# A layer-norm, attention and gate kernel on eight cores: where the bias rows are asked for, where the last two tiles are normalized, and which slots copy the edge rows

## The chip, the cores and the metric

The kernel runs on one Trainium2 chip with 8 cores. Each core takes one sequence of the batch (1024 rows of 512 numbers, float32) and works alone. The metric is the device time of the slowest core in microseconds (us), median over runs.

## The reference

```
x  = L0_attn_x                                  # (8, 1024, 512)
xn = layernorm(x)                               # no scale, no shift
q, k, v = xn @ wq, xn @ wk, xn @ wv             # 32 query heads, 8 key and value heads, 16 wide
q, k = rope(q), rope(k)
s  = (softmax(causal(q @ k.T / 4)) @ v) @ wo
g  = silu(xn @ (weight * scale[:, None]).T + bias)
out = x + s * g
```

## The kernel before

Every engine of a core has its own instruction queue, written out in one order; semaphores tie them together. The 1024 rows are 8 tiles of 128, in two halves. A PROLOGUE normalizes tiles 0 to 3, turns them (so that TensorE can contract over them), projects, rotates, and sends query and key parts through HBM into `q_stack` and `k_stack`. Then come 96 slots z of the attention: in each, TensorE computes four score blocks (`ST`, line 943) for one key head and one key tile, ScalarE takes their exponentials (`probs`, line 1257), GpSimd masks them where the tile lies on the diagonal, and TensorE weighs the values (`PV`, line 976). Between these stand the projections and the gate (line 782), and the pieces of a pass that looks for each row's maximum, the `A` units (lines 892 and 901), whose PSUM banks VectorE reduces (line 1007). The maxima of a head go over GpSimd (`S`) to TensorE, which turns them (`M`, line 912), and from there by DMA into `q_stack`.

What the change and the argument touch:

- **Bias and gate.** `F` is the product of normalized rows with the gate's weights. `Y` (line 1087, VectorE) adds the bias rows `bias_bc` to it and empties its bank. `Y 0` waits for `bias_loaded`. `TANH` (ScalarE) and `G` (two GpSimd instructions, lines 1304 and 1307, which read and write SBUF) follow each `Y`.
- **SP's queue** asks for all inputs in order, then for the stores of the key parts, `KFIRST` (the reload of two heads, which waits for these stores), `BIAS`, and the reloads of queries and keys. Its DMA requests wait in order, each for its semaphores.
- **NORM** (line 1038, VectorE) writes a normalized tile into `xn[:, n % 2]`, from where TensorE turns it (`T n`, line 920). With two buffers, `NORM n` waits for `T n-2`. `T 4` to `T 7` stand in slot 0.
- **Banks.** Pieces share four PSUM banks; a piece may be written once the reader of the piece before it in its bank is done. The places that matter here, from the kernel's own table: `A 1,2` stands in bank 3 and `A 1,5` follows it there; `A 1,3` stands in bank 0 and `T 4` follows it; `A 1,4` and then `A 1,6` stand in bank 1, `T 6` behind them; `A 1,5` is followed by `T 5` in bank 3. TensorE's order there is: M 0, A 1,0, F 3, A 1,1, 1,2, 1,3, F 3, A 1,4, 1,5, ST(0,0), T 4, A 1,6, ST(0,1), T 5, ST(0,2), A 1,7, T 6, ST(0,3), A 1,8, T 7, ST(1,0).
- **SPLIT 2,1** (line 616, GpSimd) makes the last part of a query tile; it reads and writes SBUF. GpSimd's order there is S 0, G 1 (two instructions), SPLIT 2,1, G 2 (two).
- **KEDGE** (line 1215, ScalarE) copies the rows that carry the causal edge into `k_stack` for one or two key heads; heads 8 to 15 get theirs in slots.

Of the kernel before, what the change touches and what calls it, by code (L numbers as in the profile page):

```python
# [29 lines left out]
P = 128  # L30
BANK = 512
HD = 16
KV, R = 8, 4
NC = D // P
NT = S // P
# [104 lines left out]
def a_units(s):  # L140
    return [("A", s, i) for i in range(len(UNITS[s]))]
# [5 lines left out]
EARLY_A = 6  # L147
# [95 lines left out]
SLOTS = [slot_ops(z) for z in range(NZ)]  # L243
# [127 lines left out]
    SP_SIDE[STORE_SLOT[3] + 3 + 8 * half].append(("KLATE", half))  # L371


K_SPREAD = [0, 2, 4, 6] + list(range(KV, 2 * KV))
for g, z in zip(range(KV, 2 * KV), (5, 6, 7, 10, 11, 13, 14, 15)):
    ACT_SIDE[z].append(("KEDGE", g, 1))
SPLITS = {s: 4 + s // KV for s in range(STEPS)}
SPLIT_BASE = {s: sum(SPLITS[j] for j in range(s)) for s in range(STEPS)}

# [1 line left out]
def build(nc, x, wqk, wv, wo, wf, wscale, wbias, rope_q, rope_k, edge_q, edge_k, out):  # L381
    with ExitStack() as ctx:
# [118 lines left out]
        def bank_of(piece):  # L501
            b = BANK_OF[piece]
            return pp[:, b, :] if b < BANKS else st[:, b - BANKS, :]

        def sums_of(g):

# [216 lines left out]
        @block.sync  # L723
        def _(sp):
            def side(name):
                transfer(sp, name)

            def load_tile(tile):
                sp.dma_start(w_qk[:, tile, :, :], wqk[tile]).then_inc(w_qk_loaded[tile], 16)


            load_x(sp, 0)
            load_x(sp, 1)
            load_tile(0)
            load_x(sp, 2)
            load_tile(1)
            load_x(sp, 3)
            sp.dma_start(w_v[:, :, :], wv.rearrange("(p c) n -> p c n", c=NC)).then_inc(wv_loaded, 16)
            load_x(sp, HT)
            load_x(sp, HT + 1)  # L740
            sp.dma_start(cos_sin[:, :, :], rope_q[0]).then_inc(table_loaded[0], 16)
            load_tile(4)
            sp.dma_start(cos_sin_k[:, :, :], rope_k[0]).then_inc(table_loaded[1], 16)
            load_x(sp, HT + 2)
            load_x(sp, HT + 3)
            load_tile(2)
            load_tile(3)
            sp.dma_start(w_f[:, :, :], wf.rearrange("(p c) n -> p c n", c=NC)).then_inc(wf_loaded, 16)
            sp.dma_start(scale_bc[:, :], wscale.rearrange("(a n) -> a n", a=1).to_broadcast([P, D])).then_inc(
                wf_loaded, 16)  # L750

            for name in ([("STORE", 0, 0), ("STORE", 0, 1), ("STORE", 0, 2), ("KFIRST", 0, (2,)),
                          ("KFIRST", 0, (1,)), ("KFIRST", 0, (0,)), ("BIAS", 0), ("QLOAD", 1),
                          ("KLOAD", 0), ("QLOAD", 2), ("MLOAD", 0), ("QLOAD", 3),
                          ("STORE", 2, 0), ("STORE", 2, 1), ("STORE", 2, 2), ("TABLE", 1), ("QEDGE", 4), ("QLOAD", 4)]):
                side(name)

            for z in range(NZ):
                for name in SP_SIDE[z]:
                    side(name)  # L760
            for t in OUT_ORDER[::2]:
                side(("OUT", t))
            sp.wait_ge(out_stored, 16 * NT)

        @block.tensor
        def _(pe):
# [90 lines left out]
            def small(op):  # L857
# [5 lines left out]
                if kind == "A":  # L863
                    hf, g = divmod(n, KV)
                    block, count, width, first, edge = UNITS[n][op[2]]
                    if op[2] == 0:

                        pe.wait_ge(k_first, 48)
                        if n >= FIRST_HEADS:
                            pe.wait_ge(k_loaded, 48)  # L870
                        if hf:

                            pe.wait_ge(k_late[g // HT], 48)
                        pe.wait_ge(k_edge_spread, K_SPREAD.index(n - n % 2 if n < KV else n) + 1)
                        pe.wait_ge(q_loaded[n % QBUF], 48 * (n // QBUF + 1))
                        if n % QBUF < Q_SPREAD:
                            pe.wait_ge(q_edge_spread[n % QBUF], 1)
                        else:
                            pe.wait_ge(q_edge_loaded[n % QBUF], 16)
                        if n >= QBUF:  # L880
                            pe.wait_ge(q_cleared[n % QBUF], 16 * (n // QBUF))
# [33 lines left out]
                else:  # L915
# [1 line left out]
                    pe.wait_ge(normed, n + 1)  # L917
                    streamed[:] = [max(streamed)] * len(streamed)
                    for c in range(NC):
                        mm = nc.tensor.transpose(pp[:, bank, c * P:(c + 1) * P], xn[:, n % 2, c::NC], ident[:, :])  # L920
                    mm.then_inc(turned if op in TURNED else sa_full, 1)

            def scores(z, h):
# [73 lines left out]
        def _(dve):  # L997
# [22 lines left out]
            def side(name):  # L1020
# [12 lines left out]
                elif kind == "NORM":  # L1033

                    dve.wait_ge(rstd_done, n + 1)
                    if n >= 2:
                        wait_turned(dve, ("T", n - 2))
                    nc.vector.tensor_scalar(xn[:, n % 2, :], x_t[:, n, :], mean_var[:, n, 0:1], rstd[:, n:n + 1],
                                            ALU.subtract, ALU.mult).then_inc(normed, 1)
                elif kind == "SCALE":  # L1040
                    if n == 0:
# [99 lines left out]
                side(name)  # L1141
            run(a_units(0)[:Y1_AT], [("Y", 0)])
            run(a_units(0)[Y1_AT:], [("Y", 1)])
            run(a_units(1)[:EARLY_A], [("Y", 2)])
            side(("Y", 3))
            for z in range(NZ):
                first = [("NORM", 6), ("NORM", 7)] if z == 0 else []

                run(SLOTS[z], sorted(first + DVE_SIDE[z], key=lambda n: n[0] not in ("Y", "W", "WP", "TURN")))
            for name in DVE_SIDE[NZ]:  # L1150
                side(name)
            for g in range(len(GROUPS)):
# [285 lines left out]
```

## Time and profile before

| | |
|---|---|
| median of 3 runs | 319.24 us (319.06 to 319.24) |
| the profiled execution | 318.76 us |
| its slowest core, core 1 | 316.7 us from first to last instruction |
| the other cores | 312.4 to 316.4 us |
| TensorE busy on core 1 | 302.3 us, 95% |
| VectorE, ScalarE, GpSimd busy | 238.7, 208.5, 132.4 us |
| granted TensorE clock, mean by core | 0.996 to 1.000 |

The median is the time of whole executions; the 316.7 us are the instructions of one core of one of them, so 2.06 us of that execution lie around its span. "Busy" counts instructions that overlap once. Idle time of an engine that nobody waits for costs nothing.

### The profile page before, as it was taken

Reading aid. Unit: us, or ns where it says so; the run is one execution under the profiler, and the core shown is the slowest. Engines: PE = TensorE matmul, PEld = TensorE weight load, DVE = VectorE, ACT = ScalarE, POOL = GpSimd, SP = SyncE. Lnnn points to the kernel's source line nnn. Section 1 sums busy time; section 2 is a strip of 40 time slices with the busy share of each in tenths; the row PEclk is TensorE's granted clock in tenths of the full one; section 3 lists DMA queues with packets and bytes.
Section 4 is the critical chain, followed back from the end, with each engine's and each line's share of the span. In section 5 each row is a group of like instructions: output and inputs, shape, how many; then the busy total and the mean of one; then the engine's idle time right before and its main releaser. Section 6 shows DMA issues by size and latency. Waiting matters only on the chain.

```text
span 316.7 us, 13895 instructions; the slowest of 8 cores (312.4 to 316.7 us)
## 1 busy us (share of the span) xinstructions
PE 302.3 (95%) x6063; PEld 180.9 (57%) x6063; DVE 238.7 (75%) x439; ACT 208.5 (66%) x451; POOL 132.4 (42%) x205
## 2 busy tenths in 40 slices
PE   7999998899999999999999999999999999999994
PEld 6956334476556765555657455556555555644560
DVE  3688678457998758888998867869999999920245
ACT  2153667556678748656686674766878887898950
POOL 5203878247567786435514133124122221212333
PEclk9999999999999999999999999999999999999998
DMA  7986663842133320830302004004020110000003
GB/s 167 319 286 146 121 137 94 160 96 55 50 61 96 92 73 24 192 95 5 85 4 55 2 4 121 4 3 120 5 55 2 29 31 7 2 4 2 3 2 132
DMA packets 16482, 23.30 MB, mean 74 GB/s; under 512 B 5230, under 2 KB 10278, under 8 KB 16294
## 3 DMA queue, kind: packets, MB, share of 16 engines
q1 hardware_dynamic: 15078, 20.64, 26.1%
q10 hardware_dynamic: 1344, 1.77, 1.8%
q8 instruction: 48, 0.79, 1.0%
q14 instruction: 12, 0.10, 0.1%
HBM read 16.18 MB, written 6.03 MB: 70 GB/s over the span
## 4 chain that ended last, share of the span: by engine, by line
PE 78%; DVE 9%; DMA 4%; ACT 4%; issue 3%; SPq 1%; POOL 1%; DVEq 0%; ACTq 0%; POOLq 0%
PE st L943 19%; PE pp L782 17%; PE o_ps L976 17%; PE pp L892 14%; DVE mp L1007 6%; ACT probs L1257 2%; PE pp L788 2%; PE pp L829 2%; PE pp L901 2%; DMA bias_bc<-bias 2%; DMA k_parts<-parts 2%; PE o_ps L986 1%; PE pp L920 1%; DVE y_f L1087 1%; PE pp L971 1%
## 5 line engine op out<-in xcount | busy, mean ns | idle before, releaser
L1257 ACT ACTIVATE probs<-st 128x512 f32<-128x512 f32 (+3 forms) x384 | 167.9, 492 | 65.4 <-PE st L943 63.0
L1007 DVE TENSOR_REDUCE mp<-pp 128x1 f32<-128x512 f32 (+10 forms) x297 | 172.3, 625 | 37.6 <-PE pp L901 25.9
L943 PE MATMUL st<-q_stack,k_stack 99*32 99x512 bf16 (+15 forms) x1536 | 131.6, 312 | 0.9 <-ACT probs L1257 0.6
L892 PE MATMUL pp<-k_stack,q_stack 96*32 96x512 bf16 (+15 forms) x1432 | 114.1, 312 | 1.9 <-DVE mp L1007 1.4
L1345 POOL TENSOR_SCALAR_AFFINE_SELECT probs<-probs 128x512 f32<-128x512 f32 x64 | 40.9, 638 | 104.1 <-ACT probs L1257 104.1
L976 PE MATMUL o_ps<-probs,v_ones 128*32 128x512 f32 (+3 forms) x704 | 78.3, 483 | 1.6 <-issue 1.6
L943 PEld LDWEIGHTS st<-q_stack,k_stack 99*32 99x32 bf16 x1536 | 56.4, 96 | 38.4 <-ACT probs L1257 15.9
L892 PEld LDWEIGHTS pp<-k_stack,q_stack 96*32 96x32 bf16 x1432 | 51.1, 95 | 40.0 <-issue 18.4
L901 PE MATMUL pp<-k_stack,q_stack 128*32 128x32 bf16 (+1 forms) x980 | 48.2, 186 | 0.7 <-issue 0.6
L901 PEld LDWEIGHTS pp<-k_stack,q_stack 128*32 128x32 bf16 x980 | 33.6, 97 | 14.9 <-issue 10.5
L782 PE MATMUL pp<-w_f,xn_T 128*32 128x512 f32 x256 | 33.5, 594 | 1.3 <-DVE y_f L1087 1.1
L782 PE MATMUL pp<-w_o,a_T 128*32 128x512 f32 x248 | 33.0, 592 | 0.0
L976 PEld LDWEIGHTS o_ps<-probs,v_ones 128*32 128x32 f32 x704 | 24.7, 109 | 8.2 <-issue 3.4
L1058 DVE STREAM_TRANSPOSE xn<-o_ps 128x512 f32<-128x512 f32 (+1 forms) x16 | 11.1, 691 | 17.3 <-PE o_ps L976 14.6
L782 PE MATMUL pp<-xn_T,w_qk 128*32 128x512 f32 x128 | 17.5, 593 | 0.0
L788 PE MATMUL pp<-xn_T,w_qk 128*128 128x128 f32 (+1 forms) x80 | 15.1, 342 | 0.2 <-ACT xn_T L1227 0.2
L1282 POOL CAST m_parts<-m_both 128x16 bf16<-128x16 f32 x8 | 1.6, 196 | 32.6 <-DVE m_both L1012 32.6
L1204 ACT CAST parts<-ev 128x1024 bf16<-128x1024 f32 (+1 forms) x12 | 10.6, 900 | 5.0 <-DVE ev L608 3.1
L788 PEld LDWEIGHTS pp<-xn_T,w_qk 128*128 128x128 f32 x80 | 10.5, 192 | 4.1 <-issue 3.8
L1227 ACT COPY xn_T<-pp 128x512 f32<-128x512 f32 x7 | 4.1, 584 | 10.8 <-PE pp L920 10.6
L782 PEld LDWEIGHTS pp<-w_o,a_T 128*32 128x32 f32 x248 | 9.1, 110 | 3.5 <-issue 1.8
L782 PEld LDWEIGHTS pp<-w_f,xn_T 128*32 128x32 f32 x256 | 7.5, 110 | 6.0 <-issue 3.0
(90 smaller groups left out, 267.8 us busy)
## 6 DMA issues: line engine op xcount, KB each, us to landing
q_stack<-q_parts SPq DMA_DIRECT2D x15, 192.0 KB, 3.9
q_parts<-parts SPq DMA_DIRECT2D x9, 256.0 KB, 4.4
x_t<-x SPq DMA_DIRECT2D x8, 256.0 KB, 6.8
q_stack<-q_parts SPq DMA_DIRECT2D x15, 128.0 KB, 3.7
out<-x_t SPq DMA_DIRECT2D x6, 256.0 KB, 2.3
w_qk<-wqk SPq DMA_DIRECT2D x5, 256.0 KB, 8.6
cos_sin<-rope_q SPq DMA_DIRECT2D x2, 512.0 KB, 7.0
w_f<-wf SPq DMA_DIRECT2D x1, 1024.0 KB, 12.2
```

What stands on the lines that cost most here:

```text
L782: mm = nc.tensor.matmul(to[rows, :], stationary[:, rows], moving, start=start, stop=stop)
L788: return nc.tensor.matmul(to, stationary, moving, start=start, stop=stop)
L829: mm = nc.tensor.matmul(pp[half * KROWS + j:half * KROWS + j + STRIP, bank, e * KCOLS:(e + 1) * KCOLS], w_qk[:, 4, i, e * KROWS + j:e * KR ...
L892: mm = nc.tensor.matmul(to[rows, 0:own], q_stack[0:DATA_ROWS, n % QBUF, mine], k_stack[0:DATA_ROWS, first // HALF, g, start:start + own], ...
L901: mm = nc.tensor.matmul(to[rows, own:width], q_stack[:, n % QBUF, mine], k_stack[:, first // HALF, g, None, last:last + STRIP].to_broadcas ...
L943: mm = nc.tensor.matmul(st[rows, unit % ST_BANKS, a[j]:b[j]], k_stack[0:ROWS, kt // HT, s % KV, keys_of_strip(kt, j)], q_stack[0:ROWS, s % ...
L976: mm = nc.tensor.matmul(o_ps[32 * h:32 * h + 32, first:first + n], v_ones[:, kt, s % KV, :], probs[:, z % PBUF, h, 0:n], start=(kt == 0), ...
L1007: nc.vector.tensor_reduce(mp[:, n % 2, 0 if edge else 1, block:block + count], got[:, 0:count * width].rearrange("p (b k) -> p b k", b=cou ...
L1058: nc.vector.transpose(o_t[:, n % 2, cols], sums_of(group(name))[:, cols]).then_inc(o_turned, 1)
L1204: nc.scalar.copy(parts[:, n % 2, part, :, cols], ev[:, n % 2, :, cols]).then_inc(part_copied[n], 1)
L1257: nc.scalar.activation(probs[:, z % PBUF, h, 0:n], st[:, unit % ST_BANKS, 0:n], ACT.Exp).then_inc(exp_done, 1)
L1345: nc.gpsimd.affine_select(out=probs[:, z % PBUF, :, own], in_=probs[:, z % PBUF, :, own], pattern=[[0, R], [-key, P]], compare_op=ALU.is_g ...
```

## The change

Three edits. The bias rows are asked for right behind `scale_bc`, ahead of the first stores on SP. Tiles 6 and 7 are normalized into `a_T[:, 0]` and `a_T[:, 1]`, which nothing uses before slot 13, so that they wait for no turn, and their two NORMs move on VectorE from slot 0 to places behind `Y 2`, among the reductions of `A 1`. The edge copies of heads 9 and 10 become one instruction in slot 6, and those of 11 and 12 one in slot 7; slots 10 and 11 lose theirs, and the table of counts that TensorE waits for follows.

```
-K_SPREAD = [0, 2, 4, 6] + list(range(KV, 2 * KV))
-for g, z in zip(range(KV, 2 * KV), (5, 6, 7, 10, 11, 13, 14, 15)):
-    ACT_SIDE[z].append(("KEDGE", g, 1))
+K_SPREAD = {g: n for n, heads in enumerate(((0, 1), (2, 3), (4, 5), (6, 7), (8,), (9, 10), (11, 12), (13,), (14,), (15,)))
+            for g in heads}
+for g, count, z in ((8, 1, 5), (9, 2, 6), (11, 2, 7), (13, 1, 13), (14, 1, 14), (15, 1, 15)):
+    ACT_SIDE[z].append(("KEDGE", g, count))
...
+        def normal(t):
+
+            return xn[:, t % 2, :] if t < NT - 2 else a_T[:, t % 2, :]
...
-            for name in ([("STORE", 0, 0), ("STORE", 0, 1), ("STORE", 0, 2), ("KFIRST", 0, (2,)),
-                          ("KFIRST", 0, (1,)), ("KFIRST", 0, (0,)), ("BIAS", 0), ("QLOAD", 1),
+            for name in ([("BIAS", 0), ("STORE", 0, 0), ("STORE", 0, 1), ("STORE", 0, 2), ("KFIRST", 0, (2,)),
+                          ("KFIRST", 0, (1,)), ("KFIRST", 0, (0,)), ("QLOAD", 1),
...
-                        mm = nc.tensor.transpose(pp[:, bank, c * P:(c + 1) * P], xn[:, n % 2, c::NC], ident[:, :])
+                        mm = nc.tensor.transpose(pp[:, bank, c * P:(c + 1) * P], normal(n)[:, c::NC], ident[:, :])
...
-                    if n >= 2:
+                    if 2 <= n < NT - 2:
                         wait_turned(dve, ("T", n - 2))
...
-            run(a_units(1)[:EARLY_A], [("Y", 2)])
+            run(a_units(1)[:EARLY_A], [("Y", 2), ("NORM", 6), ("NORM", 7)])
             side(("Y", 3))
             for z in range(NZ):
-                first = [("NORM", 6), ("NORM", 7)] if z == 0 else []
-
-                run(SLOTS[z], sorted(first + DVE_SIDE[z], key=lambda n: n[0] not in ("Y", "W", "WP", "TURN")))
+                run(SLOTS[z], sorted(DVE_SIDE[z], key=lambda n: n[0] not in ("Y", "W", "WP", "TURN")))
```

VectorE's queue at the end of the prologue and the start of slot 0, before the change, from A 1,0 (128x4) on; line 1087 is Y 2 and Y 3, line 1038 is NORM 6 and NORM 7:

```order
L1007 TENSOR_REDUCE mp<-pp 128x4
L1087 TENSOR_TENSOR y_f<-pp,bias_bc 128x512
L1007 TENSOR_REDUCE mp<-pp 128x1 x4
L1007 TENSOR_REDUCE mp<-pp 128x2
L1087 TENSOR_TENSOR y_f<-pp,bias_bc 128x512
L1007 TENSOR_REDUCE mp<-pp 128x1
L1038 TENSOR_SCALAR xn<-x_t,mean_var,rstd 128x512
L1007 TENSOR_REDUCE mp<-pp 128x1
L1038 TENSOR_SCALAR xn<-x_t,mean_var,rstd 128x512
L1007 TENSOR_REDUCE mp<-pp 128x2
```

The same place of the changed kernel, whose lines are numbered 5 higher:

```order
L1012 TENSOR_REDUCE mp<-pp 128x4
L1092 TENSOR_TENSOR y_f<-pp,bias_bc 128x512
L1012 TENSOR_REDUCE mp<-pp 128x1
L1043 TENSOR_SCALAR a_T<-x_t,mean_var,rstd 128x512
L1012 TENSOR_REDUCE mp<-pp 128x1
L1043 TENSOR_SCALAR a_T<-x_t,mean_var,rstd 128x512
L1012 TENSOR_REDUCE mp<-pp 128x1 x2
L1012 TENSOR_REDUCE mp<-pp 128x2
L1092 TENSOR_TENSOR y_f<-pp,bias_bc 128x512
L1012 TENSOR_REDUCE mp<-pp 128x1 x2
```

The two NORMs now stand ahead of the reductions of A 1,2 and A 1,3, where they stood behind those of A 1,6 and A 1,7.

SP's queue before the change, from the gate's weights to the first reload of queries:

```order
L748 DMA w_f<-wf 128x2048
L749 DMA scale_bc<-scale 128x512
L644 DMA k_parts<-parts 64x2x256 x6
L659 DMA k_stack<-k_parts 16x1024
L659 DMA k_stack<-k_parts 32x1x1024
L659 DMA k_stack<-k_parts 48x1x1024
L699 DMA bias_bc<-bias 128x512
L678 DMA q_stack<-q_parts 48x1x2048
```

And of the changed kernel:

```order
L753 DMA w_f<-wf 128x2048
L754 DMA scale_bc<-scale 128x512
L704 DMA bias_bc<-bias 128x512
L649 DMA k_parts<-parts 64x2x256 x6
L664 DMA k_stack<-k_parts 16x1024
L664 DMA k_stack<-k_parts 32x1x1024
L664 DMA k_stack<-k_parts 48x1x1024
L683 DMA q_stack<-q_parts 48x1x2048
```

The bias request stands nine requests earlier; what stood behind it follows the key reloads directly.

## Rows read from the trace of the kernel before

**Rows 1.** The page, busy time by engine: busy us (share of span) xinstructions.

```profile
PE 302.3 (95%) x6063; PEld 180.9 (57%) x6063; DVE 238.7 (75%) x439; ACT 208.5 (66%) x451; POOL 132.4 (42%) x205
```

**Rows 2.** Span and mean granted clock by core.

```profile
core 1: 316.7 us, clock 0.996
core 2: 312.4 us, clock 1.000
```

**Rows 3.** Core 1, chain that ended last: start us, us, what.

```profile
33.00 6.36 DMA bias_bc<-bias
```

**Rows 4.** Core 1, timeline of VectorE: start us, us, instruction, idle before and releaser.

```profile
39.38 0.69 DVE L1087 TENSOR_TENSOR y_f<-pp,bias_bc 128x512 f32<-128x512 f32 x1 [2.10 <-DMA bias_bc<-bias]
```

**Rows 5.** Core 1, timeline of TensorE: idle 1.12, M 0, idle 0.61, ST(1,0), idle 1.47.

```profile
40.13 1.06 PE L782 MATMUL pp<-w_f,xn_T 128*32 128x512 f32 x8 [1.12 <-DVE y_f L1087]
...
46.90 0.23 PE L912 MATMUL pp<-ident,m_parts 128*32 128x128 bf16 x2 [0.21 <-POOL m_parts L1288]
...
48.11 0.19 PE L901 MATMUL pp<-k_stack,q_stack 128*32 128x64 bf16 x1 [0.61 <-issue]
...
56.28 0.29 PE L943 MATMUL st<-q_stack,k_stack 99*32 99x160 bf16 x4
...
62.26 0.63 PE L976 MATMUL o_ps<-probs,v_ones 128*32 128x512 f32 x3 [1.47 <-issue]
```

**Rows 6.** Core 2, timeline of TensorE: M 0, A 1,5, T 4, ST(1,0).

```profile
45.59 0.23 PE L912 MATMUL pp<-ident,m_parts 128*32 128x128 bf16 x2 [0.23 <-POOL m_parts L1288]
...
48.91 0.25 PE L892 MATMUL pp<-k_stack,q_stack 96*32 96x192 bf16 x4
...
49.46 0.76 PE L920 MATMUL pp<-ident,xn 128*128 128x128 f32 x4
...
54.04 0.29 PE L943 MATMUL st<-q_stack,k_stack 99*32 99x160 bf16 x4
```

**Rows 7.** Core 1, scale_bc by tile: request ns and start us, then landing.

```profile
L749 SPq DMA_DIRECT2D scale_bc<-scale x1: 696/696/696, 10.3 to 10.3; - x1
...
DMA to landing us min/median/max: 13.5/13.5/13.5
```

**Rows 8.** Core 1, NORM 4 on VectorE.

```profile
33.04 1.93 DVE L1038 TENSOR_SCALAR xn<-x_t,mean_var,rstd 128x512 f32<-128x512 f32 x1
```

**Rows 9.** Core 1, GpSimd: beside NORM 4; second instruction of G 2, unhindered.

```profile
32.31 2.38 POOL L567 TENSOR_TENSOR ev<-ev,cos_sin 128x1024 f32<-128x1024 f32 x1
...
52.73 1.27 POOL L1307 TENSOR_TENSOR gate<-gate,y_f 128x512 f32<-128x512 f32 x1
```

**Rows 10.** Core 2, VectorE: Y 2, five reductions, NORM 6, NORM 7.

```profile
46.93 0.68 DVE L1087 TENSOR_TENSOR y_f<-pp,bias_bc 128x512 f32<-128x512 f32 x1
47.53 2.70 DVE L1007 TENSOR_REDUCE mp<-pp 128x1 f32<-128x512 f32 x5
...
51.27 0.54 DVE L1038 TENSOR_SCALAR xn<-x_t,mean_var,rstd 128x512 f32<-128x512 f32 x1
...
52.40 0.84 DVE L1038 TENSOR_SCALAR xn<-x_t,mean_var,rstd 128x512 f32<-128x512 f32 x1
```

**Rows 11.** Core 2, GpSimd: SPLIT 2,1 and the second instruction of G 2.

```profile
47.99 2.14 POOL L616 TENSOR_TENSOR parts<-ev,parts 128x1024 bf16<-128x1024 f32 x1
...
51.44 1.52 POOL L1307 TENSOR_TENSOR gate<-gate,y_f 128x512 f32<-128x512 f32 x1
```

**Rows 12.** Core 1, ScalarE: a two-head edge copy, slots 7 and 8, copy of slot 10.

```profile
50.41 1.04 ACT L1215 COPY k_stack<-edges 32x1024 bf16<-32x1024 bf16 x1
...
79.38 0.59 ACT L1257 ACTIVATE probs<-st 128x128 f32<-128x128 f32 x2 [0.72 <-PE st L943]
...
83.23 1.08 ACT L1257 ACTIVATE probs<-st 128x512 f32<-128x512 f32 x2 [0.51 <-PE st L943]
...
92.23 0.61 ACT L1215 COPY k_stack<-edges 32x512 bf16<-32x512 bf16 x1
```

**Rows 13.** Core 1, TensorE in slot 11.

```profile
93.20 0.24 PE L943 MATMUL st<-q_stack,k_stack 99*32 99x32 bf16 x4 [0.40 <-ACT probs L1257]
```

More of the change, by code:

```diff
@@ L873, in small @@
                             pe.wait_ge(k_late[g // HT], 48)
-                        pe.wait_ge(k_edge_spread, K_SPREAD.index(n - n % 2 if n < KV else n) + 1)
+                        pe.wait_ge(k_edge_spread, K_SPREAD[n] + 1)
                         pe.wait_ge(q_loaded[n % QBUF], 48 * (n // QBUF + 1))
@@ L1035, in side @@
                     dve.wait_ge(rstd_done, n + 1)
-                    if n >= 2:
+                    if 2 <= n < NT - 2:
                         wait_turned(dve, ("T", n - 2))
-                    nc.vector.tensor_scalar(xn[:, n % 2, :], x_t[:, n, :], mean_var[:, n, 0:1], rstd[:, n:n + 1],
+                    nc.vector.tensor_scalar(normal(n), x_t[:, n, :], mean_var[:, n, 0:1], rstd[:, n:n + 1],
                                             ALU.subtract, ALU.mult).then_inc(normed, 1)
```

## The prediction

> **What bounds the kernel now.** I read the page first: TensorE is busy 302.3 us of the 316.7 us span [rows 1], so the time falls only where one of its idle stretches goes, and grows by every new one. Then the cores: the slowest, core 1, needs 316.7 us and core 2 only 312.4 us for the same instructions [rows 2]. The metric is the slowest core, so I asked what sets these two apart. The chain that ended last runs on core 1 through the bias transfer, asked for at 33.00 and landed 6.36 us later, at 39.36 [rows 3]. VectorE's timeline shows the other side: Y 0 begins at 39.38 after 2.10 us idle for that DMA [rows 4]. TensorE's timeline shows what it costs: F 2 needs the bank that Y 0 empties and starts at 40.13 after 1.12 us idle [rows 5]. M 0, the first thing behind all of A 0, follows at 46.90 on core 1 [rows 5] and at 45.59 on core 2, where the bias had landed in time [rows 6]. The next mark is ST(1,0), behind the last turn T 7: 56.28 on core 1, 54.04 on core 2 [rows 5, 6]. So of the 4.3 us between the two cores 1.31 arise before M 0, a further 0.93 before ST(1,0) (9.38 against 8.45 us from M 0), and 1.47 is one stretch at 60.79 to 62.26 in which core 1 waits for nothing that the profile shows (releaser "issue") [rows 5].
>
> **The bias request.** It is now issued right behind scale_bc, which was asked for at 10.3 and took 13.5 us to land, so it landed at 23.8 [rows 7]. The bias has the same size (128 x 512, each row the same 2 KB). Even if it queues a full second transfer of 6.36 us behind it, it is there by 31, and Y 0 wants it only at about 37.2. Nothing stands on SP between these requests and the first store, which waits for ScalarE. The 6.36 us leave the stretch in which the key and query reloads run, and their requests come 0.9 us earlier; I count that at nothing, because TensorE is covered there by the chunks of F. Core 1 should then follow core 2's timeline to M 0: **-1.31 us** (46.90 to 45.59) [rows 5, 6]. The bounds are -1.12, the idle stretch alone [rows 5], and -1.4.
>
> **The two NORMs.** First what one costs. Alone it takes 0.54 us (NORM 6 of core 2) [rows 10]. But NORM 4 took 1.93 us, from 33.04 to 34.97, while a GpSimd tensor_tensor ran from 32.31 to 34.69 [rows 8, 9]: it finished 0.28 us after that instruction's end. The reverse shows on core 2: NORM 6 was under way (51.27 to 51.81) when G 2's second instruction began at 51.44, and that took 1.52 us [rows 10, 11], against 1.27 for the same instruction on core 1 [rows 9]. These look like operations that exclude each other, the later one waiting for the end of the earlier.
>
> The Trainium skill says this as a rule ("SBUF — State Buffer", section "SBUF: two separate sides"): VectorE and GpSimd share a pair of ports under an exclusive lock that the first holds for its whole instruction. By that rule any GpSimd instruction holds a NORM up, so the NORM's price would be its wait and not 0.54 us, which speaks against this edit; the rows agree for the one pair of kinds above, and none shows a NORM beside line 616.
>
> Now the new place, on core 2's times, which all cores approach once the bias is early. Y 2 starts at 46.93, A 1,1 is reduced from 47.53, and the five reductions A 1,1 to 1,5 take 2.70 us for 512, 288, 480, 320 and 512 columns, 1.28 ns a column [rows 10]. With some overlap A 1,1 takes 0.6, so NORM 6 is next at 48.1 to 48.2. SPLIT 2,1 began at 47.99 and ends at 50.13 [rows 11]. NORM 6 therefore ends at 50.13 + 0.28 = 50.4. A 1,2 is reduced until 50.8. NORM 7 then meets G 2's first instruction, which stands between 50.13 and 51.44 [rows 11], and ends at about 51.7. A 1,3 takes 0.6, until 52.3. Who waits: A 1,5 on TensorE stood at 48.91 and needs A 1,2's bank, so it starts at 50.8 (1.9 us idle); T 4 stood at 49.46 and needs A 1,3's bank, so it starts at 52.35 [rows 6]. From T 4 to ST(1,0) core 2 takes 4.58 us, of which about 0.45 was waiting for NORM 6 and 7, the second of which ended at 53.24, 0.8 us ahead of ST(1,0) [rows 6, 10]; the last 0.66 of that is T 7 itself, so it had waited. These waits are gone, and A 1,6 is reduced (Y 3 ahead of it) by 54.4, in time for T 6 at 54.6. So ST(1,0) comes at 52.35 + 4.1 = 56.45, which is 10.86 us after M 0, against 8.45 on core 2 and 9.38 on core 1. Core 1's 0.61 us "issue" stretch at 48.11 [rows 5] falls inside the new wait: SPLIT 2,1 ends at the same time whether NORM 6 comes at 48.2 or 48.8. So for core 1: 10.86 - 9.38 = **+1.48 us**, for core 2 +2.4. Bounds: if SPLIT 2,1 does not hold NORM 6, the two cost their 0.54 each and the 0.45 comes back, so M 0 to ST(1,0) is about 8.6 us and core 1 gains 0.8; if each wait ends 0.25 us later (the 1.52 against 1.27 of G 2) and the 0.61 is not covered, core 1 loses 2.6.
>
> **The edge copies.** In slots 10 and 11 a copy of 0.61 us stands right ahead of an exponential (it starts at 92.23) [rows 12], and TensorE idles 0.40 us for that exponential [rows 13]. Both copies leave: **-0.40 us**, at most -1.2 (two copies), at least 0 should the next wait stand right behind. In slots 6 and 7 a copy grows from 0.61 to 1.04 [rows 12]: +0.43 each, covered by ScalarE's idle 0.72 and 0.51 us there [rows 12]. Uncovered these would cost 0.9.
>
> **The sum.** On core 1: -1.31 + 1.48 - 0.40 = -0.23 us. The profiled execution took 318.76 us, 2.06 above its span, and would take 318.5. It lies 0.48 under the median of the runs, so against that I forecast 319.24 - 0.23 = **319.0 us**. The other cores: core 2 rises from 312.4 by 2.4 - 0.4 to 314.4 and does not reach core 1. A difference of 0.2%, 0.64 us, is about what a measurement of this kernel can tell from none.
>
> **Rivals.**
> 1. *The "issue" stretches shrink* (chance 0.2). The 1.47 us at 62.26 [rows 5] are none of the edits' aim. For: core 2 has none there, and the DMA requests that hang on M 0 now run 1.3 us earlier while TensorE's work does not, so whatever it fetches has more time. Against: the change removes none of these transfers. Then core 1 ends 0.5 to 1.47 us lower: 317.5 to 318.5.
> 2. *SPLIT 2,1 does not hold NORM 6, or NORM 6 gets in first* (0.18). The margin is only 48.1 against 47.99 on core 2 [rows 10, 11]. Without any hold the sum is -1.31 - 0.8 - 0.4 = -2.5: 316.7. If NORM 6 slips ahead, NORM 7 is held in its place, A 1,3 is reduced by 51.3 and not 52.3, ST(1,0) gains 1.0: 318.0.
> 3. *NORM 7 misses its gap* (0.13), the case on the slower side. If A 1,2's reduction ends after 51.44 instead of 50.8, G 2's second instruction is first, and NORM 7 ends at about 51.44 + 1.27 + 0.28 = 53.0, 1.3 us later; so does T 4. The sum becomes +1.1: 320.3. It decides from 0.6 us of extra delay of VectorE against GpSimd.
> 4. *The bias is not in the way of anything* (0.02): then only the other terms count, +1.1, 320.3. The idle stretch with the DMA as its releaser speaks against it.
>
> **How the numbers follow.** The forecast with all holds as worked out, 318.6 to 319.7, has 0.47. The range for 8 in 10 reaches into rivals 1 and 2 below and towards 3 above: 317.3 to 320.1; it leaves out the case without any hold and the worst of rival 3. Faster than 318.6: rivals 1 and 2 and a little of the forecast's own spread, 0.42; within 0.2%: 0.43; slower than 319.9: 0.15.
>
> **What would show it.** Right: no idle for the bias, Y 0 at 37.2 and M 0 near 45.6 on every core; NORM 6 about 2.2 us and NORM 7 about 0.9 us long, each ending just behind a GpSimd instruction; TensorE idle about 1.9 us at A 1,5 and 1 us at T 4; ST(1,0) near 56.4; no idle at 93.2. Wrong: NORMs of 0.54 us, with ST(1,0) near 54, which would make it 316.7; or a copy in slot 6 or 7 with TensorE idle for the exponential behind it.

## The result: 1.6% slower, and the profile after

The changed kernel took 323.84 us, the median of 4 runs (323.78 to 325.83), against 319.24 before: a ratio of 1.0161 with a 95% interval of 1.0113 to 1.0209. The forecast was 319.0 with a range of 317.3 to 320.1. Now and then the cores of one die or both run a whole execution at a lower clock and it takes several per cent longer (one of the kernel before: 334.77 us); the medians of the experiments count every execution, the ratios with their intervals leave those out. The profiled execution took 323.78 us. Its cores, where before showed 316.7 us at most [rows 2]:

```profile
core 1: 319.0 us, clock 0.985
core 2: 315.7 us, clock 0.997
...
core 6: 321.6 us, clock 0.980
```

The slowest core is now core 6. In the other three runs too the slowest core had a clock of 0.979 or 0.980, while no core before was under 0.996 in its profiled execution. So two things are to be found: what is late, and why the clock fell.

**What is late first.** The chain that ended last, on core 6 (start, us, what), now runs through stores and reloads of the query parts, and not through the bias [rows 3]:

```profile
21.56 7.19 DMA q_parts<-parts
...
28.77 0.65 ACTq L683
...
29.55 4.91 DMA q_parts<-parts
...
34.48 4.46 DMA q_stack<-q_parts
...
39.18 0.24 PE st L906 x2
```

The first store of a query part was asked for at 21.56 and landed 7.19 us later; on the same core before, it was asked for at 21.40 and landed 2.9 us later. ScalarE's queue holds the first reload (QLOAD 0, at 28.77) until then, and the last store stands behind it: 29.55. It lands at 34.46, the last reload of QLOAD 0 is asked for at 34.48, and A 0,0 starts at 39.18. The same core before, first ScalarE's requests, then SyncE's ("x2" and "x3" are requests put together, and the time is that from the first to the end of the last):

```profile
26.76 0.64 ACTq L678 DMA_DIRECT2D q_stack<-q_parts  x1
...
27.58 0.58 ACTq L644 DMA_DIRECT2D q_parts<-parts  x1
...
29.71 3.34 ACTq L678 DMA_DIRECT2D q_stack<-q_parts  x2
```

```profile
33.09 1.21 SPq L699 DMA_DIRECT2D bias_bc<-bias  x1
34.35 1.79 SPq L678 DMA_DIRECT2D q_stack<-q_parts  x3
```

and after:

```profile
30.11 4.73 ACTq L683 DMA_DIRECT2D q_stack<-q_parts  x2
...
31.68 3.11 SPq L683 DMA_DIRECT2D q_stack<-q_parts  x3
```

Before, the last reload of QLOAD 0 was asked for by 33.05, ahead of SyncE's QLOAD 1 at 34.35, and the bias request stood between them. After, QLOAD 1's requests (from 31.68) come ahead of it. The early bias transfer itself was asked for at 10.8 on core 6 and landed only 16.1 us later, at 26.9, when the first query store had long been asked for. The stretch from 24 to 26 us of core 6 shows the engines still busy. The last two columns are the busy share of the 16 DMA engines and GB/s, before:

```profile
24.00:26.00 2.00, 2.00 (x7) 0.80 (x5) 1.32 (x3) 1.27 (x2) 0.00 (x0) 1.00 0.31 64
```

after:

```profile
24.00:26.00 2.00, 2.00 (x6) 0.81 (x5) 1.31 (x3) 0.88 (x3) 0.00 (x0) 1.00 0.85 152
```

Six of the eight cores wait ahead of A 0,0, for 0.59 to 3.24 us; before, one did, for 0.15. The four cores whose bias landed latest (26.4 to 26.9 us) are those with the latest first store (6.7 to 7.2 us to its landing); on the other four the bias landed at 24.7 to 25.6 and the store took 5.2 to 5.8.

**TensorE on core 6**, from that wait on, with the marks of [rows 5, 6]:

```profile
39.18 0.26 PE L906 MATMUL st<-k_stack,q_stack 128*32 128x128 bf16 x4 [2.52 <-DMA q_stack<-q_parts]
...
50.30 0.23 PE L917 MATMUL pp<-ident,m_parts 128*32 128x128 bf16 x2 [0.21 <-POOL m_parts L1291]
...
55.53 0.27 PE L897 MATMUL pp<-k_stack,q_stack 96*32 96x192 bf16 x4 [1.74 <-DVE mp L1012]
...
57.13 1.13 PE L925 MATMUL pp<-ident,xn 128*128 128x128 f32 x4 [0.98 <-DVE mp L1012]
...
63.64 0.29 PE L948 MATMUL st<-q_stack,k_stack 99*32 99x160 bf16 x4
```

M 0 is at 50.30, where core 1 before had it at 46.90, and ST(1,0) at 63.64, where core 1 before had it at 56.28 [rows 5]. A turn (T 4) takes 1.13 us here and 0.75 on core 2. The granted clock says why; it is the third number from the right in these stretches of core 6:

```profile
38.00:40.00 2.00, 0.82 (x32) 0.61 (x36) 0.18 (x1) 2.00 (x2) 1.67 (x3) 0.82 0.95 204
40.00:42.00 2.00, 2.00 (x26) 0.73 (x22) 1.13 (x3) 1.05 (x3) 0.15 (x1) 0.50 0.97 140
...
56.00:58.00 2.00, 1.02 (x8) 0.73 (x4) 2.00 (x5) 0.60 (x1) 1.56 (x2) 0.58 0.58 114
58.00:60.00 2.00, 2.00 (x18) 1.02 (x16) 1.30 (x3) 1.18 (x2) 0.00 (x0) 0.50 0.95 334
```

It is at 0.50, the 1.2 GHz level, behind each of the two idle places: first behind 2.52 us idle, then behind 1.74 and 0.98 us with little between. Before, it was 1.00 in these stretches on all cores.

**The NORMs on core 2**, whose reloads came in time (VectorE, then GpSimd, then TensorE), against [rows 6, 10, 11]:

```profile
47.66 0.68 DVE L1012 TENSOR_REDUCE mp<-pp 128x1 f32<-128x512 f32 x1
48.26 2.27 DVE L1043 TENSOR_SCALAR a_T<-x_t,mean_var,rstd 128x512 f32<-128x512 f32 x1
...
50.81 1.12 DVE L1043 TENSOR_SCALAR a_T<-x_t,mean_var,rstd 128x512 f32<-128x512 f32 x1
```

```profile
48.11 2.13 POOL L621 TENSOR_TENSOR parts<-ev,parts 128x1024 bf16<-128x1024 f32 x1
50.20 1.45 POOL L1307 TENSOR_TENSOR gate<-gate,y_f 128x512 f32<-128x512 f32 x1
```

```profile
50.94 0.27 PE L897 MATMUL pp<-k_stack,q_stack 96*32 96x192 bf16 x4 [1.74 <-DVE mp L1012]
...
52.55 0.75 PE L925 MATMUL pp<-ident,xn 128*128 128x128 f32 x4 [0.98 <-DVE mp L1012]
...
56.78 0.29 PE L948 MATMUL st<-q_stack,k_stack 99*32 99x160 bf16 x4
```

This is the forecast's picture: NORM 6 is held until 50.53, 0.29 us behind SPLIT 2,1.

### The profile page after: what moved, and what is told of

Its sections match the earlier page's. It is cut to its first block, busy times and chain, and to the rows that moved or that the text cites. A ratio compares the mean times of both kernels' runs of the same rounds, so it can differ in the third digit from the quotient of the medians.

```text
span 321.6 us, 13891 instructions; the slowest of 8 cores (315.7 to 321.6 us)
## 1 busy us (share of the span) xinstructions
PE 305.1 (95%) x6063; PEld 180.7 (56%) x6063; DVE 240.1 (75%) x439; ACT 208.1 (65%) x449; POOL 131.8 (41%) x205
## 4 chain that ended last, share of the span: by engine, by line
PE 78%; DVE 9%; DMA 7%; ACT 2%; issue 2%; SPq 1%; POOL 0%; DVEq 0%; ACTq 0%
PE pp L787 19%; PE st L948 19%; PE o_ps L981 17%; PE pp L897 15%; DVE mp L1012 4%; DMA q_parts<-parts 4%; DMA x_t<-x 2%; PE pp L906 2%; ACT probs L1260 2%; PE pp L925 1%; DMA q_stack<-q_parts 1%; PE pp L834 1%; PE pp L976 1%; DVE a_T L1043 1%; PE pp L793 1%
## 5 line engine op out<-in xcount | busy, mean ns | idle before, releaser
L981 PE MATMUL o_ps<-probs,v_ones 128*32 128x512 f32 (+3 forms) x704 | 77.3, 483 | 0.0
L906 PE MATMUL pp<-k_stack,q_stack 128*32 128x32 bf16 (+1 forms) x980 | 47.5, 187 | 0.1
L906 PEld LDWEIGHTS pp<-k_stack,q_stack 128*32 128x32 bf16 x980 | 33.2, 97 | 15.2 <-issue 10.8
L787 PE MATMUL pp<-w_f,xn_T 128*32 128x512 f32 x256 | 34.7, 613 | 0.2 <-DVE mp L1012 0.2
L787 PE MATMUL pp<-xn_T,w_qk 128*32 128x512 f32 x128 | 18.3, 594 | 0.0
L535 POOL TENSOR_TENSOR a_pair<-xn,r_sum 128x256 f32<-128x256 f32 x15 | 9.3, 619 | 3.9 <-DVE r_sum L1070 3.9
```

Source lines behind the costliest of these rows:

```text
L535: queue.tensor_tensor(blocks(a_pair[:, pair % 2, :], cols)[:, :, side * HD:(side + 1) * HD], blocks(o_t[:, n % 2, :], cols)[:, :, 0:HD], r ...
L787: mm = nc.tensor.matmul(to[rows, :], stationary[:, rows], moving, start=start, stop=stop)
L906: mm = nc.tensor.matmul(to[rows, own:width], q_stack[:, n % QBUF, mine], k_stack[:, first // HALF, g, None, last:last + STRIP].to_broadcas ...
L981: mm = nc.tensor.matmul(o_ps[32 * h:32 * h + 32, first:first + n], v_ones[:, kt, s % KV, :], probs[:, z % PBUF, h, 0:n], start=(kt == 0), ...
```

## The experiments

Two theories stood against each other at the start. **A**: the loss is the waits themselves (late reloads, held NORMs). **B**: a good part of it is TensorE's clock behind them. And the three edits had to be told apart. Five chips were used, one for each batch; a kernel is compared only with the kernel before on its own chip, which took 319.11 us (median) on the first of them, then 324.59, 336.86, 318.81 and 318.93.

### The three edits alone, and small matmuls in the gaps

The early bias alone:

```diff
-            for name in ([("STORE", 0, 0), ("STORE", 0, 1), ("STORE", 0, 2), ("KFIRST", 0, (2,)),
-                          ("KFIRST", 0, (1,)), ("KFIRST", 0, (0,)), ("BIAS", 0), ("QLOAD", 1),
+            for name in ([("BIAS", 0), ("STORE", 0, 0), ("STORE", 0, 1), ("STORE", 0, 2), ("KFIRST", 0, (2,)),
+                          ("KFIRST", 0, (1,)), ("KFIRST", 0, (0,)), ("QLOAD", 1),
```

> Only the bias request is moved. Theory A (early bias crowds the transfers ahead of the key and query reloads): the first store of query parts on ScalarE's queue lands some 2 us later on part of the cores, A 0,0 starts 1 to 3 us late there with a DMA as its releaser, and the kernel is no faster: 319 to 322 us. Rival B (the NORM edit alone made the changed kernel slow): A 0,0 starts near 36.1 on every core, M 0 near 45.6, and the time falls by about 1.3 us to 317.9.

It took 319.0 us, 0.9998 [0.9972, 1.0024]: no gain, where the prediction's term was -1.31 us, 0.4%. No core waits for the bias any more, but six of the eight wait ahead of A 0,0, for 0.34 to 3.52 us; the longest, core 6, then a stretch of it at the lower clock:

```profile
40.20 0.30 PE L901 MATMUL st<-k_stack,q_stack 128*32 128x128 bf16 x4 [3.52 <-DMA q_stack<-q_parts]
```

```profile
40.00:42.00 2.00, 1.79 (x36) 0.83 (x40) 1.12 (x2) 0.00 (x0) 0.00 (x0) 0.53 0.95 163
```

Core 6 had the second longest span, 316.9 us; core 3, with 2.95 us of that wait and a clock of 0.72 from 38 to 42 us, the longest, 317.8. Cores 4 and 5 had no such wait and needed 312.4 and 313.8. So the transfer's new place takes one wait from some cores and puts another on others, and the slowest core decides.

The first query store tells the same in the profiled executions on all chips whose clock was up. With the bias first it landed 4.3 to 7.5 us after its request (40 cores of five kernels, median 6.0); with the bias at its old place after 2.3 to 5.2 us (40 cores of five kernels, median 3.8). That store is late on all cores; only on some is the reload behind it then late for A 0,0.

The NORMs and their buffer alone (`normal(n)` and the two lists of the change):

> Only the two NORMs are moved, into the other buffer and behind Y 2. Theory A (held by GpSimd, TensorE idles 1.7 and 1.0 us, and TensorE's granted clock then falls to half for some 6 us on part of the cores): about 1.5 to 2.4 us for the wait and up to 3 us for the clock, 321 to 323 us. Rival B (the wait alone, no clock): 320.5 to 321. Rival C (only the bias edit hurts): 319.2.

321.07 us, 1.0056 [1.0033, 1.0078]. Every core waits 0.98 us at T 4 and 0.58 to 1.75 us at A 1,5. The longest span, 321.5 us, is that of core 0, which met both that wait and the old one for the bias, each with the lower clock behind it (TensorE's rows, then the clock):

```profile
41.35 1.07 PE L786 MATMUL pp<-w_f,xn_T 128*32 128x512 f32 x8 [2.16 <-DVE y_f L1091]
...
54.95 0.27 PE L896 MATMUL pp<-k_stack,q_stack 96*32 96x192 bf16 x4 [1.75 <-DVE mp L1011]
```

```profile
42.00:44.00 2.00, 2.00 (x28) 0.65 (x24) 1.82 (x4) 1.98 (x2) 1.88 (x2) 0.62 1.06 207
...
58.00:60.00 2.00, 2.00 (x24) 1.05 (x20) 0.72 (x2) 1.21 (x3) 0.00 (x0) 0.50 1.00 311
```

The edge copies alone:

> Only the edge copies are moved. Theory A: TensorE's idle 0.40 us in slot 11 goes, 318.8 us. Rival B: the next wait takes its place, 319.2. Rival C: the longer copies in slots 6 and 7 delay an exponential that TensorE waits for, 319.7 to 320.

318.47 us, 0.9964 [0.9950, 0.9978]: the only edit that gains (by the two medians it is 0.64 us, 0.2%). The kernel with the NORMs alone, with small matmuls on a bank nobody reads:

```diff
-WARM = {("T", 0): 38, ("C", ("E", 0, 0), 0): 9}
+WARM = {("T", 0): 38, ("C", ("E", 0, 0), 0): 9, ("A", 1, 5): 30, ("T", 4): 18}
```

> As the kernel with only the NORMs moved, but 30 small matmuls (128 columns, bf16, into the bank of sums that is not in use yet) stand ahead of A 1,5 and 18 ahead of T 4, where TensorE otherwise idles 1.7 and 1.0 us. Theory A (the idle stretch costs twice, the second time by the clock): the granted clock stays at 1.00 from 50 to 62 us on all cores and the time is 1.5 to 3 us below that kernel, 320 to 321. Rival B (the clock falls for another reason, or costs nothing): same time as that kernel, within 0.3 us.

320.23 us, 1.0011 [0.9988, 1.0035]: 0.45% less than the same kernel without them. In the profiled execution the clock was 1.00 on all eight cores from 34 to 68 us; without them it fell on five.

### Where the bias transfer may stand

On the next chip (before: 324.59 us, 11 runs) the clock of many cores was at 0.81 from about 34 to 50 us in every kernel, the one before too. No ratio with an interval could be formed, so the differences of time in this batch decide nothing; the rows still show who waits for what. The early bias with a second, useless copy of the same transfer at the old place (Y 3 then waits for the copy too):

```diff
+            elif kind == "AGAIN":
+                eng.dma_start(gate[:, NT - 1, :], wbias.rearrange("(a n) -> a n", a=1).to_broadcast([P, D])).then_inc(
+                    bias_loaded, 16)
...
-            for name in ([("STORE", 0, 0), ("STORE", 0, 1), ("STORE", 0, 2), ("KFIRST", 0, (2,)),
-                          ("KFIRST", 0, (1,)), ("KFIRST", 0, (0,)), ("BIAS", 0), ("QLOAD", 1),
+            for name in ([("BIAS", 0), ("STORE", 0, 0), ("STORE", 0, 1), ("STORE", 0, 2), ("KFIRST", 0, (2,)),
+                          ("KFIRST", 0, (1,)), ("KFIRST", 0, (0,)), ("AGAIN", 0), ("QLOAD", 1),
...
```

> The bias rows are asked for early, and a second, useless copy of them (into a buffer that is written only later) goes out at the old place, between the key and the first query reload, so that the requests behind it come no earlier than before. Theory A (the early transfer delays the first query store): A 0,0 still starts 1 to 3 us late on part of the cores, as with the early bias alone. Rival B (the reloads of later heads, asked for 1 to 2 us sooner, crowd out those of head 0): A 0,0 starts near 36.1 on all cores, and the time falls below 318.5.

324.07 us (5 runs), 0.16% under before. The transfer at its old place, which holds QLOAD 1 back, does not keep the wait away: core 1 had 2.85 us of it. The bias behind the first three stores and ahead of the key reloads:

```diff
-            for name in ([("STORE", 0, 0), ("STORE", 0, 1), ("STORE", 0, 2), ("KFIRST", 0, (2,)),
-                          ("KFIRST", 0, (1,)), ("KFIRST", 0, (0,)), ("BIAS", 0), ("QLOAD", 1),
+            for name in ([("STORE", 0, 0), ("STORE", 0, 1), ("STORE", 0, 2), ("BIAS", 0), ("KFIRST", 0, (2,)),
+                          ("KFIRST", 0, (1,)), ("KFIRST", 0, (0,)), ("QLOAD", 1),
```

> The bias rows are asked for behind the key stores and ahead of the key reloads, where SP otherwise waits for the stores to land, at about 28 us. Theory A: the first query store is as before, the bias lands by 35, so neither Y 0 nor A 0,0 waits: 318.0 us. Rival B (any 256 KB more between 28 and 33 us delay the key and query reloads): A 0,0 starts 0.5 to 1.5 us late, 319 or more.

323.27 us (6 runs), 0.41% under; waits ahead of A 0,0 on two cores, 0.54 and 2.44 us. The buffer alone, the NORMs where they were:

> NORM 6 and 7 write into the unused buffer and wait for no turn, but stay in their old places in slot 0. Theory A (the place among GpSimd's long instructions is what costs): NORM 6 takes 0.5 to 1.6 us, no idle at A 1,5, clock 1.00, time within 0.3 us of before. Rival B (the other buffer costs by itself): NORMs over 2 us and a time like that of the kernel with both, 321 us.

323.75 us (6 runs), 0.26% under. No core waits 0.4 us or more at A 1,5, and NORM 6 took 0.54 us on core 0 and 1.58 on core 2: the buffer by itself does not bring the long hold. What it costs in time this batch cannot show. The kernel after, once more:

> The changed kernel itself, beside the others on one chip. Theory A (the late reloads and the held NORMs add up on the same core, each with its stretch of half clock): 321 to 324 us, above the sum of the parts measured alone (0, +1.9 and -0.6 us). Rival B (the parts just add): 320.4.

327.32 us (8 runs), 0.84% over before, without an interval.

### The whole beside its parts

The first batch for this is of little use: most cores of that chip had a granted clock near 0.91 over the whole run, whatever the kernel, which covers what a short stretch at 0.50 does. The after kernel with small matmuls ahead of A 0,0 as well:

```diff
+WARM = {("T", 0): 38, ("C", ("E", 0, 0), 0): 9, ("A", 0, 0): 24, ("A", 1, 5): 30, ("T", 4): 18}
```

> The kernel after, once more, so that it stands beside its parts on one chip. If the three edits' costs add, it lies where the parts measured alone put it: 0.0% for the bias, +0.56% for the NORMs, -0.36% for the edge copies, so +0.2%, 319.9 us where the kernel before takes 319.2. If the late first unit of A 0 and the held NORMs make each other worse (two stretches at the lower clock on one core, which each had only one alone), it is +1.2 to +1.7%, 323 to 324.7 us, with the slowest core one that shows a granted clock of about 0.98 over its span and an idle stretch of 1 us or more ahead of A 0,0.

> The kernel after, with small matmuls on a bank that nobody reads, which compute nothing that is used: 24 ahead of A 0,0, 30 ahead of A 1,5 and 18 ahead of T 4, so that TensorE is not idle in the three waits. The waits themselves stay (A 0,0 starts at 38 to 40 us on most cores, A 1,5 near 51). If the clock is what the waits cost beyond their own length, it is 1.00 from 34 to 68 us on all cores, and the time falls by about 0.6 to 1.1% against the kernel after, 2 to 3.5 us. If the cost is the waits themselves, it stays within 0.2% of the kernel after, or 0.2 to 0.4% above it on cores whose reloads come in time, since 24 small matmuls take 1.5 us (30 took 1.85).

> The kernel after with the two NORMs back in their old place and buffer: the early bias and the edge copies alone. If costs add: 0.0 - 0.36 = -0.36%, 318.1 us where before takes 319.2, and the kernel after would be 0.56% above it. If the NORMs' hold is what makes the early bias cost something (the one idle stretch comes 12 us behind the other), this kernel is still at -0.2 to -0.4% and the kernel after 1.2% or more above it. If instead the early bias costs by itself more than its own run showed, this kernel is at +0.3% or more.

> The kernel after with the bias request back in its old place: the NORMs and the edge copies alone. If costs add: +0.56 - 0.36 = +0.2%, 319.9 us where before takes 319.2. A 0,0 starts near 36.3 on all cores without a wait; A 1,5 and T 4 wait 1.7 and 1.0 us on cores whose bias landed in time, less on the others. If the kernel after is 1% or more above this one on this chip, the early bias costs that 1% in the company of the NORMs, though it cost nothing alone.

Against before (336.86 us): after 339.76 us (+0.86%, without an interval), with small matmuls 1.0116 [1.0080, 1.0151], bias and edges 1.0020 [0.9987, 1.0053], NORMs and edges 1.0087 [1.0049, 1.0125]. Where the clock is down anyway, no gain from the small matmuls is seen, and the two kernels with the NORM edit that have an interval still lie above before.

The same four on another chip (before: 318.81 us):

> The kernel after, beside its parts on one chip. On the cores at a full clock of the chip before, its core spans had a mean of 317.3 us against 315.4 for the kernel before. Expected: +0.7 to +1.6% against before, mean of the core spans 2 to 3 us higher, slowest cores at 321 to 322 us with a granted clock of about 0.98 over their span.

> The kernel after with 24, 30 and 18 small matmuls ahead of A 0,0, A 1,5 and T 4, which compute nothing that is used. If the lower clock behind the idle stretches is most of the loss: 1.00 on every core from 34 to 68 us, slowest core at 318 to 319 us, 0.7 to 1.1% below the kernel after and 0 to 0.5% above before. If the waits themselves are the loss: within 0.2% of the kernel after.

> Early bias and edge copies, the NORMs in their old place. If the NORM edit carries the whole loss: -0.2 to -0.4% against before, and no core with a clock below 0.99 over its span. If the early bias is part of the loss: +0.2% or more.

> NORMs and edge copies, the bias at its old place. If the NORM edit carries the whole loss, it lies within 0.3% of the kernel after, +0.5 to +1.2% against before. If the early bias adds to it only in company with the NORMs, the kernel after is 0.6% or more above it.

| kernel | median us | against before, 95% | mean core span us |
|---|---|---|---|
| before | 318.81 | | 314.60 |
| after | 322.67 | 1.0102 [1.0073, 1.0131] | 317.04 |
| after, small matmuls | 320.34 | 1.0046 [1.0027, 1.0065] | 316.48 |
| bias and edges | 319.12 | 1.0011 [0.9985, 1.0037] | 314.22 |
| NORMs and edges | 321.94 | 1.0073 [1.0045, 1.0102] | 316.93 |

The last column is the mean over all cores of all runs of that kernel whose clock over the span was above 0.97 (36 to 188 spans).

So the NORM edit carries the loss: with it the kernel is 0.9% slower than without (1.0102 against 1.0011). The bias edit in its company adds 0.3% (1.0102 against 1.0073), which is within the two intervals' widths; beside the edge copies alone it takes their gain away (1.0011, between the two values expected). About half of the loss is the clock: 0.56% comes back with the small matmuls, though 24 of them delay A 0,0 to 37.2 to 38.1 us on seven cores. "Half" is rough, as each of the two ratios is uncertain by 0.2 to 0.3%; for the NORMs alone, on the first chip, it was 0.45 of 0.56%.

The other executions bear the clock out. In all 26 with the NORM edit that the ratios on full-clock chips use (after here and at first, NORMs alone, NORMs and edges), one to six cores had a clock under 0.99 over their span; in the 21 with small matmuls, and in the 67 of the kernel before, none had.

The profiled execution of the kernel after in this batch shows the clock's price by itself. Cores:

```profile
core 0: 314.7 us, clock 0.999
core 1: 317.1 us, clock 0.980
...
core 6: 320.6 us, clock 0.982
```

TensorE of core 0 and of core 1:

```profile
51.03 0.27 PE L897 MATMUL pp<-k_stack,q_stack 96*32 96x192 bf16 x4 [1.74 <-DVE mp L1012]
52.64 0.75 PE L925 MATMUL pp<-ident,xn 128*128 128x128 f32 x4 [0.98 <-DVE mp L1012]
```

```profile
50.98 0.27 PE L897 MATMUL pp<-k_stack,q_stack 96*32 96x192 bf16 x4 [1.69 <-DVE mp L1012]
52.58 1.13 PE L925 MATMUL pp<-ident,xn 128*128 128x128 f32 x4 [0.98 <-DVE mp L1012]
```

Both start A 0,0 at 36.3 without a wait and stand at T 4 within 0.06 us of each other; only core 1's clock falls (0.51 from 52 us, then 0.50 to 62), and it ends 2.4 us later. Cores 0, 2 and 3 (314.5 to 314.7 us, clock 0.999 to 1.000) are what the forecast said of an undisturbed core, 314.4. Core 6 has a reload 2.69 us late, the lower clock behind it, the held NORMs and the lower clock again: 320.6. With small matmuls in the gaps, core 6 of the same batch had a clock of 1.00 throughout:

```profile
56.00:58.00 2.00, 2.00 (x31) 1.27 (x30) 1.58 (x4) 1.72 (x4) 0.00 (x0) 1.00 1.00 269
```

and the slowest core needed 317.1 us. Theory B holds for roughly half, A for the rest.

### Two other placements

On a fifth chip (before: 318.93 us). The NORMs some 3.8 us earlier, behind A 0's last reduction, with the bias behind the first three stores, the buffer and the edge copies:

```diff
             run(a_units(0)[Y1_AT:], [("Y", 1)])
-            run(a_units(1)[:EARLY_A], [("Y", 2), ("NORM", 6), ("NORM", 7)])
+            for name in [("NORM", 6), ("NORM", 7)]:
+                side(name)
+            run(a_units(1)[:EARLY_A], [("Y", 2)])
```

> NORM 6 and 7 right behind A 0's last reduction (VectorE idles 2.0 us there on core 2), with the turned-output buffer; bias behind the first three stores and edge copies as in the kernel after. If the hold by the 2.14 us GpSimd instruction is what they cost at their new place: both take 0.5 to 0.8 us here, A 1,5 and T 4 do not wait, no clock below 1.00 behind 50 us, and the time is 0.5 to 1.0% below that of the kernel after's neighbours with the NORM edit, -0.4 to +0.1% against before. The other theory, that any NORM ahead of the small GpSimd instructions of M 0 delays M 0: M 0 comes 0.5 to 1.1 us later behind the last unit of A 0, and the time is +0.1 to +0.4% against before.

320.17 us, 1.0031 [1.0005, 1.0057]. Core 2, VectorE, GpSimd and TensorE:

```profile
44.51 1.00 DVE L1043 TENSOR_SCALAR a_T<-x_t,mean_var,rstd 128x512 f32<-128x512 f32 x2
```

```profile
44.65 0.45 POOL L1287 CAST m_parts<-mp 128x16 bf16<-128x16 f32 x1 [0.78 <-DVE mp L1012]
45.18 0.40 POOL L1289 TENSOR_TENSOR m_rest<-mp,m_parts 128x16 f32<-128x16 f32 x1
45.64 0.20 POOL L1291 CAST m_parts<-m_rest 128x16 bf16<-128x16 f32 x1
```

```profile
46.28 0.23 PE L917 MATMUL pp<-ident,m_parts 128*32 128x128 bf16 x2 [0.65 <-POOL m_parts L1293]
```

Here the two NORMs take 1.00 us together, against 2.27 and 1.12 apart, and A 1,5 and T 4 no longer wait 0.45 us or more on any core: it was the place beside a 2.13 us GpSimd instruction that cost. Each theory of the expectation had a part right. The first had the rows of the NORMs; the second the time and its reason: two of the four small GpSimd instructions of M 0 take 0.45 and 0.40 instead of 0.20 and 0.22, and M 0 waits 0.65 instead of 0.23 [rows 6], which is 0.4 us and less than the 0.5 to 1.1 expected. Beside that, with the bias in this place, seven cores wait ahead of A 0,0, three of them for 3.04 to 3.56 us. The bias in the middle and the edge copies alone:

> Bias behind the first three stores and ahead of the key reloads, edge copies as in the kernel after, NORMs in their old place. If the early bias costs by its transfer standing ahead of the first stores: A 0,0 waits at most 1 us on most cores, -0.4 to -0.7% against before. If any place ahead of the reloads delays them as much: -0.3 to +0.2%, as the kernel with the bias first and the same edge copies.

320.82 us, 1.0065 [1.0039, 1.0090]: the worst miss of the expectations. The chain of core 3 shows why:

```profile
27.90 6.88 DMA q_parts<-parts
...
34.80 5.19 DMA q_stack<-q_parts
```

Its bias request, at 28.23, runs beside the last store of the query parts, which was asked for at 27.90 and lands only 6.88 us later. A 0,0 waits 3.69 us there, and 1.79, 3.22 and 3.05 on three more cores; cores without this wait needed 311.9 to 313.9 us, those with over 3 us of it 317.2 to 317.4. Over the 16 cores of these last two kernels the split is clean: the last store took 6.4 to 7.2 us on the seven cores that wait 1.79 us or more, and 4.9 to 5.4 on the nine others, while the first store took 2.4 to 4.0 on all. So here the transfer delays the store beside it, as the early one delayed the first. Why it hits only cores 3, 5, 7 and, in one of the two, 1 is open. The kernel with the NORMs in the gap has the same bias place and edge copies and is no slower (1.0031), so in the gap the NORMs cost nothing that can be measured here. Of all versions with an interval only the edge copies alone have one that lies below 1.

## Why the prediction was wrong

- **The bias request** is the first step that failed: "I count that at nothing, because TensorE is covered there by the chunks of F". It stands in the sum at 0. The wait for the bias did go, and Y 0 began at 37.34 on core 2, as forecast for 37.2. But the transfer lands as late as 26.9 us and leaves the DMA engines busy (0.85 against 0.31 from 24 to 26 us), the first query store lands after 7.19 us instead of 2.9, and since ScalarE's queue is in order, its late landing holds the first reload, the last store and, with them, the two other reloads. The cover ends with A 0,0, which was only 0.7 us behind the last landing before (32.7 + 2.9 = 35.6 against 36.35 on core 6). Core 6 of after started A 0,0 at 39.18, 3.1 us behind the 36.10 of core 1 before. A second effect, QLOAD 1 asked for ahead of the last part of QLOAD 0, is seen in the rows, but not proved to matter: with the useless copy at the old place one core still waited 2.85 us. The bias edit was to bring 0.4%; alone it brought nothing (0.9998), which is the size rival 4 named, but not its reason: that wait was real and went.
- **The NORMs**: the mechanism and its sizes came as worked out (M 0 to ST(1,0) 11.06 us on core 2 against 10.86; NORM 6 2.27 against 2.2, NORM 7 1.12 against 0.9; the idle 1.74 and 0.98 against 1.9 and 1). By the rule of the Trainium skill ("SBUF — State Buffer", section "SBUF: two separate sides") GpSimd and a VectorE operation in a two-port mode, or with two SBUF inputs, hold the shared ports for a whole instruction, and the later one waits. The traces of after and of the placement in the gap agree, in both directions (0.29 us between the ends; 0.45 for a 0.20 us cast). The prediction left the rule's condition on VectorE's mode out; which mode a NORM runs in no trace here shows. In time, though, the edit was to cost 1.48 us, 0.46%, and cost 0.9% beside the other two; the next step accounts for about 0.56% of that.
- **What the sum lacked** is the clock, the second step that failed: the new waits of 1.9 and 1 us stand in it at their length alone, and 1.2 GHz behind them at nothing. Core 6 is at the lower level for about 3.4 us between 38 and 44 us and 6.8 us between 56 and 64 us, by the clocks of the 2 us stretches. From A 0,0 to M 0 it needs 11.12 us and core 2 before 9.49 (1.6 more); from M 0 to ST(1,0) 13.34 against the 10.86 forecast (2.5 more). With the 3.1 us of the late start that is 7.2 us at ST(1,0): 63.64 against 56.45.
- **The edge copies**: no idle is left at the two copies' slots, so the 0.40 went as forecast. Alone they brought 0.36% by the ratio, 1.15 us, near the bound of 1.2, and 0.64 us by the medians; the trace shows only the 0.40, and whether there is more, and where from, stays open. Beside the early bias no gain is seen (1.0011).
- **Rival 1** held on core 6, which has no 1.47 us "issue" stretch. Behind ST(1,0) it needs 258.0 us and core 1 before 260.4, 2.5 less: 0.40 (which the forecast had) and 1.47 of it are named, 0.6 are not. So the 7.2 us shrink by 2.1, and 5.1 is what core 6 (321.6) stands above the forecast of 316.5. Nothing shows that the edits did it: core 2 of the same execution has such a stretch of 0.99 us, and others are back elsewhere (1.78 us on core 4 of the bias-and-edges kernel, 1.94 on core 1 with the edge copies alone). Rival 2 is refuted, rival 3 too: NORM 7 came in time.
- **The size of the loss** is 1.6% [1.1, 2.1] in the first 4 runs and 1.0% [0.7, 1.3] on the one other chip with a full clock; on two chips with a lowered clock it is 0.8 and 0.9%, without an interval. The parts alone give 0.0 + 0.56 - 0.36 = 0.2%; why the whole costs more is only partly settled. The metric is the slowest of eight cores, and each edit makes other cores late: after has cores at 314.5, at 317 and at 320.6 us in one execution. That fits, but a kernel with the waits pinned to one core was not tried.

## What to carry to other kernels

A transfer that is moved to an earlier place is paid by whatever is stored or loaded next: look up how much slack the first dependent transfer has, and which requests stand behind it in an in-order queue, before it is counted at nothing. Put a price on a new idle stretch of TensorE not by its length alone but also by what the clock does behind it, and on an operation moved in front of others by what the other engine holds at that moment. Where the metric is the slowest core, a gain on the typical core is worth nothing if the edit gives some core a new wait.

## What the runs showed of the hardware

- Two idle stretches of 1.7 and 1.0 us with 0.6 us between them were followed by some 3 to 10 us at 1.2 GHz on some cores and by nothing on others that had the same rows; it cost 2.4 us on core 1 above. Idle stretches of 2.2 and 3.2 us (cores 0 and 4 of after) passed without a fall, as did the held NORMs behind them; 2.5 us on core 6 did not. 30 small matmuls (1.85 us) and 18 (1.18 us) in the gaps kept it at 1.00 on all cores, in the profiled executions of both batches whose chip granted 1.00 there before.
- A VectorE normalization and a GpSimd instruction exclude each other, in either order: a 0.5 us NORM took 2.27 us behind a 2.13 us GpSimd instruction, and a 0.20 us cast of 16 columns took 0.45 us beside a NORM.
- The 256 KB stores of the query parts on core 6 landed after 3.4 us in the median before and 4.9 after, the longest after 7.19. With the bias transfer still under way ahead of it the first store took 4.3 to 7.5 us (40 cores), without it 2.3 to 5.2; in the last placement one took 6.88 beside the bias transfer.
